# Separate wait for the identity, and the query stacks cleared in eight pieces during the first norm

## The chip, the cores and the metric

One Trainium2 chip, all eight of its cores. They run the same program without exchanging anything: each computes 256 of the 2048 rows of the output, and keeps for itself what it needs of the whole sequence (1024 tokens of one of the two batches). The metric is the device time of the slowest core, in microseconds; a time below is the median of several executions where nothing else is said.

## The reference

A small transformer stack on x of shape (2, 1024, 128), 16 heads of 8 channels:

```python
x = x + attn_a(layernorm(x))   # causal, keys and values from a latent of 32 through an exact gelu, with biases
x = x + moe(layernorm(x))      # 64 experts in 8 groups, 4 groups and then 6 experts picked, one shared expert
x = x + attn_b(layernorm(x))   # scores times exp(-0.01 |t - s|), no causal mask
x = x + moe(layernorm(x))
```

The part that the change touches is the first line, up to the scores:

```python
xn = (x - mean) / sqrt(var + 1e-5)
q  = xn @ Wq + bq
kv_latent = gelu(xn @ Wkd + bkd); lat = kv_latent[..., :32] + kv_latent[..., 32:]
kv = lat @ Wku + bku
```

## The kernel before

The program is a row of phases, each a block in which the five engines run their own lists; a block ends when all of them are done. The phases are norm 1, projection 1, attention 1, norm 2, experts 1, norm 3, projection 2, attention 2, norm 4, experts 2. Within a block the engines wait for each other by semaphores, in the order in which the lines stand for each engine; SP issues the DMAs, and all of them go through one hardware queue.

Norm 1 (`norm_phase` with `start`). SP issues two DMAs for the halves of x (512 tokens each, L233), then the eight weights of the dictionary `first`, the identity ahead of the others and bv last (L235, each counts 16 on `first_loaded`), then seven weights of `later` and x once more in the core's own order (L237, L238). VectorE takes the statistics of each half (L252, L256) and adds eps (L258). GpSimd raises to the power -1/2 (L297), VectorE makes the shift (L263). The first half of xn is written by ScalarE (L349), the second by VectorE (L269, four instructions of 128x128, scale and shift read from `ve`). VectorE's order is statistics 0, statistics 1, shift 0, shift 1 and then the second half. GpSimd starts with two memsets of `v_group` (L291 and L292), which are needed only by the attention. TensorE waits until all of `first` has landed, and then transposes xn in eight pieces (L332) with the identity; ScalarE copies the result to xnT (L357). The phase is used three times more without `start`, for norms 2 to 4.

Projection 1 (`project_first`). TensorE makes the two halves of the latent for two chunks of 512 tokens (L425), then 16 jobs on a ring of four banks: eight of q (L434, f32) and eight of k (L439, f16), and the values at last (L444). ScalarE applies gelu and takes the high part of each job (L469). VectorE scales wq and the biases (L476, L477, waited for by TensorE's first q job), splits the latent weights (L480) and converts every job to f16 (L494) into q_flat or k_stack, and places the values (L500). The query stack `q_stack` holds each head's rows in a tensor of their own with zeros in the rows of the other heads. So GpSimd clears all of it with one memset (`clear`, L374 and L375; 8192 columns of 4 bytes) and SP, once that is done and a group of q_flat is ready, copies the rows of the four heads of that group by DMA (L418, 16 in all). SP waits for the copies at the end.

Attention 1 starts with scores of q_stack and k_stack for the maxima of the rows (L1001), after a wait for the `later` weights. The second projection has a clear of its own, of another tensor (L692), which SP waits for in the same way.

Of the kernel before, what the change touches and what calls it, by code (L numbers as in the profile page):

```python
# [17 lines left out]
ALU = mybir.AluOpType  # L18
# [6 lines left out]
D = C // H  # L25
# [4 lines left out]
HG = 4  # L30
# [55 lines left out]
def kernel_program(nc, ins, spread, out):  # L86
    with ExitStack() as whole:
# [10 lines left out]
        def phase(label, scope, like=None):  # L98
            phases[label] = Phase(nc, whole, scope, label, phases.get(like))
            return phases[label]  # L100
# [18 lines left out]
        w = {key: keep(f"w_{key}", shape, dt) for group in (first, later) for key, (_, shape, dt) in group.items()}  # L119
        x_tok = keep("x_tok", [P, KT, C], F32)  # L120
        v_group = keep("v_group", [P, KT, NG, HG, 32], F32)
        wh = keep("wh", [P, PAIRS + 1, 3 * P], F16)
        wl = keep("wl", [P, PAIRS + 1, 3 * P], F16)
        first_loaded, later_loaded, second_loaded = (
            whole.enter_context(nc.semaphore(s)) for s in ("first_loaded", "later_loaded", "second_loaded"))
        attn_first = keep("attn_tok", [P, KT, NG, HG, D], F32)

        with ExitStack() as layer:
            def lb(s, shape, dt):  # L130
                return layer.enter_context(nc.sbuf_tensor(s, shape, dt))
            q_stack = lb("q_stack", [P, NG, HG, T], F16)
            k_stack = lb("k_stack", [P, NG, T], F16)
            with ExitStack() as scope:
                x_first = scope.enter_context(nc.sbuf_tensor("x_first", [P, KT, C], F32))
                xnT = scope.enter_context(nc.sbuf_tensor("xnT_1", [P, T], F32))
                q_flat = scope.enter_context(nc.sbuf_tensor("q_flat", [P, NG, T], F16))
                with ExitStack() as norm:
                    norm_phase(nc, phase("norm1", norm), x_first, KT, w, xnT, bank,
                               start=(ins["x"], ins["x_own_order"], x_tok, v_group, first_loaded,  # L140
                                      [(w[k], first[k][0]) for k in first], later_loaded,
                                      [(w[k], later[k][0]) for k in later]))
                project_first(nc, phase("project1", scope), w, xnT, v_group, q_flat, q_stack, k_stack, bank)
            with ExitStack() as scope:
                attention_phase(nc, phase("attention1", scope), CausalScores(w, q_stack, k_stack), w, v_group,
                                attn_first, bank, later=(later_loaded, len(later)),
                                aside=(ins["experts"], wh, wl, x_tok))
        w |= {key: keep(f"w_{key}", shape, dt) for key, (_, shape, dt) in second.items()}
        with ExitStack() as layer:
            xh, xl = (layer.enter_context(nc.sbuf_tensor(s, [P, T], F16)) for s in ("xh", "xl"))  # L150
            score = layer.enter_context(nc.sbuf_tensor("score", [P, KT, E], F32))
            with ExitStack() as scope:
                xnT = scope.enter_context(nc.sbuf_tensor("xnT_2", [P, T], F32))
# [37 lines left out]
def norm_phase(nc, ph, x, tiles, w, xnT, bank, halves=None, attention=None, start=None):  # L191
# [24 lines left out]
    def part(k):  # L216
        return slice(per * k, per * (k + 1))
# [6 lines left out]

    with nc.Block() as block:  # L225
        if start:
            x_in, x_own_order, x_tok, v_group, first_loaded, first, later_loaded, later = start

            @block.sync
            def _(sp):  # L230
                x_tiles = x_in.rearrange("(t p) c -> p t c", p=P)
                for k in range(chunks):
                    sp.dma_start(x[:, part(k), :], x_tiles[:, part(k), :]).then_inc(x_loaded[k], 16)  # L233
                for dst, src in first:
                    sp.dma_start(dst.ap(), src).then_inc(first_loaded, 16)  # L235
                for dst, src in later:
                    sp.dma_start(dst.ap(), src).then_inc(later_loaded, 16)  # L237
                sp.dma_start(x_tok[:, :, :], x_own_order.rearrange("(t p) c -> p t c", p=P)).then_inc(later_loaded, 16)  # L238
# [47 lines left out]

        @block.gpsimd
        def _(pool):
            if start:

                nc.gpsimd.memset(v_group[:, :, :, :, D:D + 1], 1.0)  # L291
                nc.gpsimd.memset(v_group[:, :, :, :, D + 1:], 0.0)  # L292
            pool.wait_ge(preset, 1)
            for k in range(chunks):

                pool.wait_ge(var_ready, k + 1)
                nc.gpsimd.tensor_tensor(ve[:, 2, part(k)], ve[:, 0, part(k)], ve[:, 1, part(k)], ALU.pow)\  # L297
                    .then_inc(rstd_ready, 1)

        @block.tensor  # L300
        def _(pe):
            if attention:
                attn_tok, wo = attention

                def turn(k):
                    for t in some(k):
                        last = nc.tensor.transpose(bank(k % 2)[:, columns(t)],
                                                   attn_tok[:, t].rearrange("p g h d -> p (g h d)"), ident[:, :])
                    last.then_inc(attn_turned, 1)
                for k in range(chunks):  # L310
                    turn(k)
                for k in range(chunks):

                    pe.wait_ge(attn_ready, k + 1)
                    for t in some(k):
                        last = nc.tensor.matmul(bank(2 + k % 2)[:, columns(t)], attnT[:, t * P:(t + 1) * P], wo[:, :],
                                                start=True, stop=True)
                    last.then_inc(out_ps, 1)
            elif start:
                pe.wait_ge(first_loaded, 16 * len(first))  # L320

            def logits(k):

                pe.wait_ge(xnT_ready, k + 1)
                for t in some(k):
                    last = nc.tensor.matmul(bank(LOGITS + k)[:, t % per * E:(t % per + 1) * E], xnT[:, t * P:(t + 1) * P],
                                            w["gate"][:, :], start=True, stop=True)
                last.then_inc(logits_ps, 1)
            for t in range(tiles):

                pe.wait_ge(xn_ready[t // per], t % per + 1)
                nc.tensor.transpose(bank(4 + t // per)[:, columns(t)], xn[:, t, :], ident[:, :]).then_inc(turned, 1)  # L332
                if halves and t % per == per - 1 and t >= per:
                    logits(t // per - 1)
            if halves:
                logits(chunks - 1)
# [37 lines left out]
def clear(nc, stack):  # L374
    return nc.gpsimd.memset(stack[:, :, :, :].rearrange("p s h t -> p (s h t)").bitcast(U32), 0)  # L375

def project_first(nc, ph, w, xnT, v_group, q_flat, q_stack, k_stack, bank):

# [10 lines left out]
    RING = 4  # L392
    taken = ph.sb("high_of_low_rows", [P, RING, BANK], F16)
    (scaled, weight_high, weight_split, gelu_ps, gelu_ready, lat_ready, lat_taken, lat_split, qk_ps, taken_ready,
     stacked, v_ps, placed, cleared) = ph.sem(
        "scaled", "weight_high", "weight_split", "gelu_ps", "gelu_ready", "lat_ready", "lat_taken", "lat_split", "qk_ps",
        "taken_ready", "stacked", "v_ps", "placed", "cleared")
    jobs = [(o, g, k) for o in range(2) for g in range(NG) for k in range(chunks)]
    factors, stacks = w["factors"], (q_flat, k_stack)

# [1 line left out]
        return slice(k * BANK, (k + 1) * BANK)  # L402

    with nc.Block() as block:
        @block.gpsimd
        def _(pool):

            clear(nc, q_stack).then_inc(cleared, 1)

        @block.sync  # L410
        def _(sp):
            sp.wait_ge(cleared, 1)
            for g in range(NG):

                sp.wait_ge(stacked, (g + 1) * chunks)
                for h in range(HG):
                    rows = slice(PITCH1 * h, PITCH1 * (h + 1))
                    sp.dma_start(q_stack[rows, g, h, :], q_flat[rows, g, :]).then_inc(placed, 16)  # L418
            sp.wait_ge(placed, 16 * NG * HG)

        @block.tensor
        def _(pe):
            for k in range(chunks):
                for part in range(2):
                    nc.tensor.matmul(bank(2 * k + part)[0:LROWS, :], w["wkd"][:, part, :], xnT[:, chunk(k)],  # L425
                                     start=True, stop=True).then_inc(gelu_ps, 1)
# [20 lines left out]

        @block.scalar
        def _(act):
            nc.scalar.activation(wku_high[:, :], w["wku"][:, :], ACT.Copy, scale=factors[0:LROWS, MLATW:MLATW + 1])\  # L450
                .then_inc(weight_high, 1)
            for k in range(chunks):
# [20 lines left out]

        @block.vector
        def _(dve):
            nc.vector.tensor_scalar(wq[:, :, :], w["wq"][:, :, :], QS, None, ALU.mult).then_inc(scaled, 1)  # L476
            nc.vector.tensor_scalar(bias[:, :], w["qk_bias"][:, :], QS, None, ALU.mult).then_inc(scaled, 1)  # L477
            dve.wait_ge(scaled, 2)
# [1224 lines left out]
```

## Time and profile before

| | us |
|---|---|
| median of 3 runs | 537.78 (537.71 to 539.4) |
| the profiled execution, its own time | 539.66 |
| its span on the slowest core (core 3) | 537.9 |
| spans of the eight cores | 531.1 to 537.9 |

| engine, core 3 | busy us | share |
|---|---|---|
| TensorE | 438.3 | 81% |
| VectorE | 346.2 | 64% |
| ScalarE | 305.5 | 57% |
| GpSimd | 200.5 | 37% |

The busy shares are means over ten phases with different limits. The change works in the first 42 us, norm 1 and projection 1, and is read from the timeline there. A row of the timeline gives start and duration of a run of like instructions, the engine, the line, output and inputs, how many there are, and in brackets how long the engine had been idle and what ended that.
### The profile page before, as it was taken

How to read it: one execution, taken by the hardware profiler on the slowest of the kernel's cores; microseconds unless marked ns; L12 is line 12 of the kernel's file. 1: busy time of each engine (PE TensorE's matmuls, PEld its weight loads, DVE VectorE, ACT ScalarE, POOL GpSimd, SP SyncE). 2: the span in 40 equal slices, each digit the busy share in tenths (PEclk: the TensorE clock that was granted, in tenths of full speed). 3: DMA queues.
4: the chain of work that ended last, by engine and by line, in shares of the span. 5: the costliest groups of instructions: out<-in, count | busy, mean ns of one | idle time of the engine just before them, and what ended most of it. 6: DMA issues, size and time to landing. Idle time of an engine off the chain costs nothing. (4 is left out here: it accounts for less than half of the span.)

```text
span 537.9 us, 7978 instructions; the slowest of 8 cores (531.1 to 537.9 us)
## 1 busy us (share of the span) xinstructions
PE 438.3 (81%) x2615; PEld 209.3 (39%) x2615; DVE 346.2 (64%) x945; ACT 305.5 (57%) x562; POOL 200.5 (37%) x235
## 2 busy tenths in 40 slices
PE   0777699999888566999999999967466898865996
PEld 0322123334222253344444444423232544433885
DVE  3699999999600247597665656645787888116664
ACT  2480059989898434455455544535624865854564
POOL 3501004586764210355555555543400110210554
PEclk9987589999999967799999999996965999995898
DMA  4432002313200005300000000000010000000000
GB/s 118 130 78 89 1 1 67 108 49 104 76 0 1 0 2 155 87 1 1 0 1 1 2 0 1 0 1 1 1 39 0 1 2 1 1 2 0 2 1 12
DMA packets 9465, 15.32 MB, mean 28 GB/s; under 512 B 2096, under 2 KB 6576, under 8 KB 9104
## 3 DMA queue, kind: packets, MB, share of 16 engines
q1 hardware_dynamic: 9424, 14.81, 9.8%
q8 instruction: 21, 0.34, 0.3%
q14 instruction: 20, 0.16, 0.1%
HBM read 13.06 MB, written 0.13 MB: 25 GB/s over the span
## 5 line engine op out<-in xcount | busy, mean ns | idle before, releaser
L1080 ACT ACTIVATE prob_attention<-ps 128x512 f32<-128x512 f32 (+1 forms) x224 | 115.0, 592 | 56.4 <-PE ps L1026 55.9
L1580 POOL TENSOR_TENSOR hl_moe<-hidden_moe,hh_moe 128x512 f16<-128x512 f32 (+1 forms) x99 | 98.8, 998 | 100.5 <-ACT hh_moe L1426 99.4
L1426 ACT ACTIVATE hh_moe<-hidden_moe 128x512 f16<-128x512 f32 (+1 forms) x99 | 55.4, 559 | 83.7 <-DVE hidden_moe L1546 81.7
L1546 DVE TENSOR_TENSOR hidden_moe<-ps,gated_moe 128x512 f32<-128x512 f32 (+1 forms) x96 | 57.9, 603 | 62.1 <-DVE gated_moe L1538 48.5
L1001 PE MATMUL ps<-k_stack,q_stack 128*128 128x512 f16 (+3 forms) x304 | 83.9, 356 | 14.8 <-DVE k_stack L1194 3.6
L1026 PE MATMUL ps<-q_stack,k_stack 128*128 128x256 f16 (+3 forms) x352 | 73.0, 301 | 4.0 <-ACT prob_attention L1080 3.2
L1223 POOL TENSOR_SCALAR_AFFINE_SELECT prob_attention<-prob_attention 128x512 f32<-128x512 f32 x48 | 29.5, 635 | 121.9 <-ACT prob_attention L1080 121.9
L1255 PE MATMUL ps<-xl,wh 128*128 128x512 f16 (+1 forms) x198 | 71.0, 358 | 1.7 <-PEq L225 1.7
L1256 PE MATMUL ps<-xh,wl 128*128 128x512 f16 (+1 forms) x198 | 70.7, 357 | 0.0
L1257 PE MATMUL ps<-xh,wh 128*128 128x512 f16 (+1 forms) x198 | 70.6, 357 | 0.0
L1172 DVE TENSOR_REDUCE half_max_attention<-ps 128x1 f32<-128x512 f32 x96 | 62.5, 685 | 1.2 <-PE ps L1001 0.7
L1040 PE MATMUL ps<-prob_attention,v_group 128*32 128x256 f32 (+3 forms) x704 | 57.9, 435 | 5.7 <-ACT o_sum_attention L1055 4.3
L1538 DVE SCALAR_TENSOR_TENSOR gated_moe<-ps,act_g_moe 128x512 f32<-128x512 f32 (+1 forms) x96 | 57.0, 594 | 0.6 <-PE ps L1257 0.2
L1178 DVE CUSTOM_DVE_ANT_0 junk_attention<-ps,w_causal 128x128 bf16<-128x128 f32 (+3 forms) x128 | 54.7, 485 | 4.0 <-PE ps L1001 3.1
L1444 ACT ACTIVATE act_g_moe<-ps 128x512 f32<-128x512 f32 (+1 forms) x99 | 50.5, 510 | 4.6 <-PE ps L1257 4.6
L1001 PEld LDWEIGHTS ps<-k_stack,q_stack 128*128 128x128 f16 x304 | 26.6, 103 | 65.5 <-DVE half_max_attention L1178 25.6
L1026 PEld LDWEIGHTS ps<-q_stack,k_stack 128*128 128x128 f16 x352 | 30.3, 99 | 39.8 <-ACT prob_attention L1080 29.0
L1201 DVE RECIPROCAL inverse_attention<-ps 128x16 f32<-128x16 f32 (+1 forms) x12 | 2.8, 236 | 59.0 <-PE ps L1013 59.0
L1255 PE MATMUL ps<-hl_moe,wh 128*128 128x512 f16 (+1 forms) x99 | 34.6, 350 | 2.8 <-POOL hl_moe L1580 2.8
L1381 PE MATMUL ps<-comb_moe,w_pick 128*128 128x512 f16 (+1 forms) x96 | 33.9, 353 | 1.2 <-ACT comb_moe L1430 1.2
L1256 PE MATMUL ps<-hh_moe,wl 128*128 128x512 f16 (+1 forms) x99 | 34.6, 349 | 0.0
L1257 PE MATMUL ps<-hh_moe,wh 128*128 128x512 f16 (+1 forms) x99 | 34.6, 349 | 0.0
(150 smaller groups left out, 553.9 us busy)
## 6 DMA issues: line engine op xcount, KB each, us to landing
raw_weights_attention<-in_experts SPq DMA_DIRECT2D x11, 576.0 KB, 3.7
w_pick<-in_pick SPq DMA_DIRECT2D x1, 1024.0 KB, 14.6
q_stack<-q_flat SPq DMA_DIRECT2D x16, 64.0 KB, 2.0
w_k_decay<-in_k_decay SPq DMA_DIRECT2D x1, 960.0 KB, 10.9
w_b_wu<-in_b_wu SPq DMA_DIRECT2D x1, 864.0 KB, 7.4
x_first<-in_x SPq DMA_DIRECT2D x2, 256.0 KB, 4.0
x_tok<-in_x_own_order SPq DMA_DIRECT2D x1, 512.0 KB, 16.1
w_b_wq<-in_b_wq SPq DMA_DIRECT2D x1, 512.0 KB, 4.7
```

The lines of the kernel that those rows point to most:

```text
L1001: last = nc.tensor.matmul(at[:, col:col + k1 - k0], scores.q(g, h)[:, i * P:(i + 1) * P], scores.k(g, h)[:, k0:k1], start=True, stop=True)
L1026: last = nc.tensor.matmul(dst[:, col:col + q1 - q0], scores.k(g, b)[:, j * P:(j + 1) * P], scores.q(g, b)[:, q0:q1], start=True, stop=True)
L1040: last = nc.tensor.matmul(bank(O_BANK + half)[32 * h:32 * h + 32, q0 - half * BANK:q1 - half * BANK], v_group[:, jv, g, h, :], prob[:, (g ...
L1080: nc.scalar.activation(prob[:, n % PROBS, h, 0:width], bank(S_BANKS + t % ST_BANKS)[:, 0:width], ACT.Exp, scale=scores.scale).then_inc(exp ...
L1172: last = nc.vector.tensor_reduce(maxima[:, places[0]:places[0] + 1], at[:, 0:width].rearrange("p (i w) -> p i w", w=width), AX.X, ALU.max)
L1255: nc.tensor.matmul(dst, high_w, low, start=first, stop=False)
L1256: nc.tensor.matmul(dst, low_w, high, start=False, stop=False)
L1257: return nc.tensor.matmul(dst, high_w, high, start=False, stop=last)
L1426: nc.scalar.activation(hh[:, u % RING, :], hidden[:, u % RING, :], ACT.Copy).then_inc(high_done, 1)
L1538: nc.vector.scalar_tensor_tensor(out=gated[:, u % RING, :], in0=bank(UP + u % 2)[:, 0:width], scalar=1.0 / (XS * WS), in1=act_g[:, u % RIN ...
L1546: nc.vector.tensor_tensor(hidden[:, u % RING, :], turn_bank("P", u)[:, 0:width], gated[:, u % RING, :], ALU.mult)\
L1580: nc.gpsimd.tensor_tensor(hl[:, u % RING, :], hidden[:, u % RING, :], hh[:, u % RING, :], ALU.subtract)\
```

## The change

One semaphore is added for the identity, `ident_loaded`; the first of the eight loads counts on it, the other seven on `first_loaded`. The transposes of norm 1 wait for `ident_loaded` alone. TensorE, ScalarE and VectorE wait for the seven others at the head of projection 1.

The memset of `q_stack` goes from projection 1 to norm 1, in eight pieces of two heads each (1024 columns of 4 bytes): five ahead of the first power, one behind the first power, two behind the second. The two memsets of `v_group` go behind them. The semaphore `cleared` of projection 1 goes away with SP's wait for it; the end of the norm's block stands between the clears and the copies now. Projection 2 keeps its clear.

```diff
@@ kernel_program
-        first_loaded, later_loaded, second_loaded = (
-            whole.enter_context(nc.semaphore(s)) for s in ("first_loaded", "later_loaded", "second_loaded"))
+        ident_loaded, first_loaded, later_loaded, second_loaded = (
+            whole.enter_context(nc.semaphore(s)) for s in ("ident_loaded", "first_loaded", "later_loaded", "second_loaded"))
...
-                project_first(nc, phase("project1", scope), w, xnT, v_group, q_flat, q_stack, k_stack, bank)
+                project_first(nc, phase("project1", scope), w, xnT, v_group, q_flat, q_stack, k_stack, bank,
+                              (first_loaded, 16 * (len(first) - 1)))
@@ norm_phase
-                for dst, src in first:
-                    sp.dma_start(dst.ap(), src).then_inc(first_loaded, 16)
+                for n, (dst, src) in enumerate(first):
+                    sp.dma_start(dst.ap(), src).then_inc(first_loaded if n else ident_loaded, 16)
...
         @block.gpsimd
         def _(pool):
+            def clear_some(n0, n1):
+
+                for n in range(n0, n1):
+                    g, h = divmod(2 * n, HG)
+                    clear(nc, q_stack[:, g:g + 1, h:h + 2, :])
             if start:
-
+                clear_some(0, 5)
+            pool.wait_ge(preset, 1)
+            for k in range(chunks):
+
+                pool.wait_ge(var_ready, k + 1)
+                nc.gpsimd.tensor_tensor(ve[:, 2, part(k)], ve[:, 0, part(k)], ve[:, 1, part(k)], ALU.pow)                    .then_inc(rstd_ready, 1)
+                if start:
+                    clear_some(5 + k, 6 + 2 * k)
+            if start:
                 nc.gpsimd.memset(v_group[:, :, :, :, D:D + 1], 1.0)
                 nc.gpsimd.memset(v_group[:, :, :, :, D + 1:], 0.0)
-            pool.wait_ge(preset, 1)
-            for k in range(chunks):
-
-                pool.wait_ge(var_ready, k + 1)
-                nc.gpsimd.tensor_tensor(ve[:, 2, part(k)], ve[:, 0, part(k)], ve[:, 1, part(k)], ALU.pow)\
-                    .then_inc(rstd_ready, 1)
...
-                pe.wait_ge(first_loaded, 16 * len(first))
+                pe.wait_ge(ident_loaded, 16)
@@ project_first
-        @block.gpsimd
-        def _(pool):
-
-            clear(nc, q_stack).then_inc(cleared, 1)
-
         @block.sync
         def _(sp):
-            sp.wait_ge(cleared, 1)
...
         def _(pe):
+            pe.wait_ge(*first)
...
         def _(act):
+            act.wait_ge(*first)
...
         def _(dve):
+            dve.wait_ge(*first)
```

## Rows read from the trace of the kernel before

**Rows 1.** The page's first line: span of the slowest core, spans of all.

```profile
span 537.9 us, 7978 instructions; the slowest of 8 cores (531.1 to 537.9 us)
```

**Rows 2.** The list of the cores: span and mean granted clock.

```profile
core 4: 534.7 us, clock 0.902
```

**Rows 3.** Timeline of core 3, 0 to 17 us.

```profile
0.80 0.31 POOL L291 MEMSET v_group<- 128x128 f32 x1 [0.29 <-POOLq L1695]
...
0.97 2.60 POOL L292 MEMSET v_group<- 128x2944 f32 x1
...
5.20 0.17 DVE L258 TENSOR_SCALAR ve_norm<-mv_norm 128x4 f32<-128x4 f32 x1
...
5.52 1.01 POOL L297 TENSOR_TENSOR ve_norm<-ve_norm 128x4 f32<-128x4 f32 x1 [1.95 <-DVE ve_norm L258]
...
7.31 0.17 DVE L258 TENSOR_SCALAR ve_norm<-mv_norm 128x4 f32<-128x4 f32 x1
...
7.56 1.01 POOL L297 TENSOR_TENSOR ve_norm<-ve_norm 128x4 f32<-128x4 f32 x1 [1.03 <-DVE ve_norm L258]
...
7.58 1.65 ACT L349 ACTIVATE xn_norm<-x_first,ve_norm 128x128 f32<-128x128 f32 x4 [5.50 <-DVE ve_norm L263]
...
8.81 1.11 DVE L269 TENSOR_SCALAR xn_norm<-x_first,ve_norm 128x128 f32<-128x128 f32 x4
...
15.05 1.97 PE L332 MATMUL ps<-w_ident,xn_norm 128*128 128x128 f32 x8 [15.05 <-DMA w_bv<-in_bv]
```

**Rows 4.** Timeline of core 3, 17 to 46 us.

```profile
17.92 6.92 POOL L375 MEMSET q_stack<- 128x8192 uint32 x1 [9.35 <-POOLq L225]
...
17.96 6.23 PE L425 MATMUL ps<-xnT,w_wkd 128*96 128x512 f32 x8 [0.94 <-PEq L225]
17.96 7.16 DVE L476 TENSOR_SCALAR wq_scaled_project<-w_wq 128x512 f32<-128x512 f32 x1 [8.04 <-PEq L225]
...
20.60 0.28 PEld L425 LDWEIGHTS ps<-xnT,w_wkd 128*96 128x96 f32 x1 [0.57 <-issue]
21.46 0.28 PEld L425 LDWEIGHTS ps<-xnT,w_wkd 128*96 128x96 f32 x1 [0.57 <-issue]
...
25.26 7.74 PE L434 MATMUL ps<-xnT,wq_scaled_project 128*128 128x512 f32 x16 [1.06 <-DVE bias_scaled_project L477]
...
29.39 9.91 SPq L418 DMA_DIRECT2D q_stack<-q_flat  x16
...
41.45 4.21 PE L1001 MATMUL ps<-k_stack,q_stack 128*128 128x128 f16 x14 [2.65 <-PEq L404]
```

**Rows 5.** Timeline of core 0, 0 to 46 us.

```profile
9.84 1.97 PE L332 MATMUL ps<-w_ident,xn_norm 128*128 128x128 f32 x8 [9.84 <-DMA w_bv<-in_bv]
...
36.24 4.17 PE L1001 MATMUL ps<-k_stack,q_stack 128*128 128x128 f16 x14 [3.28 <-PEq L404]
```

**Rows 6.** Timeline of core 4, 0 to 46 us.

```profile
13.29 1.97 PE L332 MATMUL ps<-w_ident,xn_norm 128*128 128x128 f32 x8 [13.29 <-DMA w_bv<-in_bv]
...
39.69 4.20 PE L1001 MATMUL ps<-k_stack,q_stack 128*128 128x128 f16 x14 [3.29 <-PEq L404]
```

**Rows 7.** DMA issues of core 3: size and us from issue to landing.

```profile
w_ident<-in_ident SPq DMA_DIRECT2D x1, 64.0 KB, 3.8
```

**Rows 8.** Groups by shape, GpSimd, core 3: the second projection's clear; busy us, mean ns.

```profile
L375 POOL MEMSET q_stack<- 128x2048 uint32 x1 | 1.8, 1804 | 3.0 <-POOLq L225 3.0
```

**Rows 9.** Timeline of core 3 in the second projection, 376 to 390 us.

```profile
383.43 2.30 POOL L697 TENSOR_TENSOR plain_project<-lat_raw_project,plain_high_project 96x1024 f16<-96x1024 f32 x1 [0.76 <-ACT plain_high_project L622]
...
384.97 3.10 DVE L657 TENSOR_TENSOR sides<-lat_sides_project,side_high_project 96x1024 f16<-96x1024 f32 x1 [0.55 <-ACT side_high_project L609]
385.70 1.29 POOL L689 TENSOR_TENSOR q_flat<-q_value_project,high_of_low_rows_project 128x256 f16<-128x256 f32 x2
```

**Rows 10.** Timelines of core 1 and core 2: TensorE's latent products.

```profile
13.76 5.25 PE L425 MATMUL ps<-xnT,w_wkd 128*96 128x512 f32 x8 [0.94 <-PEq L225]
...
13.75 6.31 PE L425 MATMUL ps<-xnT,w_wkd 128*96 128x512 f32 x8 [0.94 <-PEq L225]
```

More of the change, by code:

```diff
@@ L139, in kernel_program @@
                     norm_phase(nc, phase("norm1", norm), x_first, KT, w, xnT, bank,
-                               start=(ins["x"], ins["x_own_order"], x_tok, v_group, first_loaded,
+                               start=(ins["x"], ins["x_own_order"], x_tok, v_group, q_stack, ident_loaded, first_loaded,
                                       [(w[k], first[k][0]) for k in first], later_loaded,
                                       [(w[k], later[k][0]) for k in later]))
-                project_first(nc, phase("project1", scope), w, xnT, v_group, q_flat, q_stack, k_stack, bank)
+                project_first(nc, phase("project1", scope), w, xnT, v_group, q_flat, q_stack, k_stack, bank,
+                              (first_loaded, 16 * (len(first) - 1)))
             with ExitStack() as scope:
@@ L226, in norm_phase @@
         if start:
-            x_in, x_own_order, x_tok, v_group, first_loaded, first, later_loaded, later = start
+            x_in, x_own_order, x_tok, v_group, q_stack, ident_loaded, first_loaded, first, later_loaded, later = start
             @block.sync
@@ L375, in clear, with project_first @@
     return nc.gpsimd.memset(stack[:, :, :, :].rearrange("p s h t -> p (s h t)").bitcast(U32), 0)
-def project_first(nc, ph, w, xnT, v_group, q_flat, q_stack, k_stack, bank):
+def project_first(nc, ph, w, xnT, v_group, q_flat, q_stack, k_stack, bank, first):
     chunks = T // BANK
@@ L394, in project_first @@
     (scaled, weight_high, weight_split, gelu_ps, gelu_ready, lat_ready, lat_taken, lat_split, qk_ps, taken_ready,
-     stacked, v_ps, placed, cleared) = ph.sem(
+     stacked, v_ps, placed) = ph.sem(
         "scaled", "weight_high", "weight_split", "gelu_ps", "gelu_ready", "lat_ready", "lat_taken", "lat_split", "qk_ps",
-        "taken_ready", "stacked", "v_ps", "placed", "cleared")
+        "taken_ready", "stacked", "v_ps", "placed")
     jobs = [(o, g, k) for o in range(2) for g in range(NG) for k in range(chunks)]
```

## The prediction

> **What bounds the kernel now.** I read the views in this order. First the page and the list of cores: the span of the profiled execution is 537.9 us and belongs to core 3, while the same program takes 531.1 us on core 0 and 534.7 us on core 4 [rows 1, 2]. The kernel's time is that of the slowest core, so the question is what makes core 3 late. Then the timeline of its first 18 us: TensorE's first transposes (L332) start at 15.05 us, and the row names a DMA, the one of w_bv, as what ended the wait, although their data had long been there: ScalarE writes the first half of xn from 7.58 to 9.23 us and VectorE the second from 8.81 to 9.92 us [rows 3]. On core 0 the same transposes start at 9.84 us, on core 4 at 13.29 us [rows 5, 6]. The first scores of the attention (L1001) start at 41.45 us on core 3, 36.24 us on core 0 and 39.69 us on core 4 [rows 4 to 6], which is 26.4 us after the first transpose on each of them (41.45 - 15.05, 36.24 - 9.84, 39.69 - 13.29). What is left of the span behind that start is 496.5, 494.9 and 495.0 us [rows 1, 2, 4 to 6]. So the landing of the last of eight weight loads goes into the time one to one, and most of the difference of the cores is made there.
>
> Next the timeline of the projection on core 3 [rows 4]. TensorE works from 17.96 us for 6.23 us on the latent products (L425) and then waits 1.06 us until L434 can start at 25.26 us. The releaser is VectorE's scaling of the bias, behind L476, which has taken 7.16 us for 128x512 elements. The reason stands in the row above: the memset of q_stack (L375) on GpSimd runs from 17.92 to 24.84 us, and L476 ends 0.28 us after it. A VectorE tensor_scalar from SBUF to SBUF in f32 stood still while GpSimd wrote. From L434's start to the attention it is 16.2 us (41.45 - 25.26), filled by VectorE's 16 conversions and by SP, which issues the 16 copies of q_stack in 9.91 us; both need L434's first results and nothing else. The part behind keeps its length.
>
> **The change, part by part.** (a) *Transposes wait for the identity alone.* The identity is issued at about 1.85 us as the third DMA and lands 3.8 us later [rows 7], at about 5.7 us, ahead of the first xn. The 5.1 us between 9.92 and 15.05 are no longer waited for by the transposes. The same wait, for the seven other loads, now stands at the head of the projection on TensorE, ScalarE and VectorE. Nothing is queued behind it but the projection itself, and it cannot end before 15.05 us on core 3 (9.84 on core 0, 13.29 on core 4). Taken alone it bounds the start of L425 at 15.05 instead of 17.96 us.
>
> (b) *The eight clears on GpSimd.* Two sizes of that memset give the price: 6.92 us for 8192 columns and 1.80 us for 2048 [rows 4, 8], so 0.834 ns a column and 0.10 us on top. A piece of 1024 columns takes 0.95 us, and in a row 0.91 us apart (the memsets L291 and L292 start 0.17 us apart for 128 columns, 0.06 us more than the columns take [rows 3]). GpSimd's order in the norm becomes: five pieces from 0.80 us to 0.80 + 4 x 0.91 + 0.95 = 5.4 us; the power L297 (1.01 us); one piece; the second L297; two pieces; and behind them the memsets of v_group, which stood first before (0.17 + 2.60 us [rows 3]).
>
> What they do to VectorE is not shown by the trace in this place, so I bound it. Lower bound nothing: the rows of L258 and L269 are then as before, and GpSimd is through at 8.57 + 1.9 + 2.8 = 13.2 us. Upper bound: VectorE waits for the end of every GpSimd instruction in a row. I take the upper bound, because its rows are nearest. L476 is the same operation as L258 and L269 (tensor_scalar, f32, SBUF to SBUF), and it waited 6.9 us. And in the second projection L657 was issued at 384.97 us while L697 ran on GpSimd until 385.73; it ended at 388.07, although its 1024 columns take about 1.1 us: it had waited for the two L689 behind L697 too, up to 386.99 us [rows 9] (the same 3.10 us on all eight cores). A waiting VectorE instruction was not let in between GpSimd instructions that follow each other.
>
> By that, on core 3: L258 of the first half, due at 5.20, waits for the fifth piece (5.4), so the first L297 starts at 5.7 instead of 5.52 and ends at 6.7. The sixth piece runs to 7.65, and L258 of the second half, due at 7.31, waits 0.35 us for it. It drags the shift, ScalarE's half (now 7.95 to 9.6) and the second L297 (now 7.9 to 8.9). L269 is due at 9.15, but from 8.9 GpSimd has 2 x 0.93 + 0.17 + 2.60 = 4.6 us in a row, until 13.5 us. L269's four take 1.11 us, up to 14.6; the last transpose ends 0.42 us later, and the copy by ScalarE with the end of the block takes 0.94 us (15.05 + 1.97 to 17.96 [rows 3, 4]). L425 starts at **16.0 us** on core 3, behind the loads' 15.05, which costs nothing then; and at about the same 16.0 us on every core, since GpSimd's chain is the same everywhere. That is 2.0 us earlier on core 3 (17.96), as early as before on core 4 (13.29 + 2.9 = 16.2) and 3.3 us later on core 0 (9.84 + 2.9 = 12.7 [rows 5]), whose span had 6.8 us to spare.
>
> (c) *The projection without the memset.* VectorE's scaling takes about 0.4 us and lies under L425. L434 follows L425 at once. L425 took 5.25 us on core 1 and 6.31 us on core 2 [rows 10], the ends of the eight cores. The spread is TensorE's clock: L425's weight loads, and so its eight matmuls, stand 0.85 us apart (20.60 to 21.46), 6.83 us in all if it stayed so, while L434's sixteen take 7.74 us, 0.48 us each [rows 4], about half. By that pace this is the step from the level of 1.2 GHz to that of 2.4 GHz (the page's slices don't show it this early). With n instructions at 0.85 and the rest at 0.43 us, 5.25 to 6.31 us answer to a step 3.6 to 5.8 us into L425. After the change four transposes stand ahead of it instead of eight in a row, so I take 6.0 us, bounds 5.25 and 6.83. The old gap from L425's start to L434's was 7.30 us; the new one is 6.05: 1.25 us saved, bounds 0.45 and 2.0.
>
> (d) *SP* loses its wait for the memset, which was over at 24.84 us, 4.5 us ahead of the first copy: nothing. SP's issues in the norm keep their order; one of them counts on another semaphore: nothing. The norms and projections of the second half of the program issue what they issued before: nothing.
>
> **The sum** on the profiled execution: attention starts at 16.0 + 6.05 + 16.2 = 38.25 us in place of 41.45, and it does so on all cores; behind it the slowest keeps 496.5 us as core 3 has them, so the span is 534.8 us, 3.1 us less. That execution took 539.66 us for its span of 537.9, 1.76 us more, so 536.5 us. The median of the runs shown is 537.78 us, 1.9 us under the profiled one. With the same 1.76 and 496.5 us it answers to a slowest core whose loads land at 13.2 us instead of 15.05. After the change that landing is hidden behind GpSimd's chain, so the time is 536.5 us also there. Against the median the gain is only 1.3 us, 0.24%, although 3.1 us go from the profiled execution.
>
> **The rule weighed.** The Trainium skill, page "SBUF — State Buffer", section "Who interferes with whom", says that VectorE in a mode with two ports and GpSimd share a pair of ports under a lock, held for the whole instruction, and that the second to issue is fully blocked until the first finishes. By L476's row the trace agrees. Read to the letter, the lock would be free after each piece, which is rival 2 below; L657's row [rows 9] speaks against that.
>
> **The rivals.**
> 1. *VectorE isn't held by the pieces* (L269 reads its two scalars from SBUF, L476 had immediates, so it may run otherwise). Then the block ends with GpSimd at 13.2 + 0.3 us, and L425 starts at 13.5 us or with the loads (13.2 to 15.05), say 14.0: 14.0 + 6.05 + 16.2 + 496.5 + 1.76 = 534.5 us, 533.8 to 535.8.
> 2. *VectorE gets the ports after the first piece in the way and keeps them for its four instructions*: L269 from 9.85 to 11.0 us, GpSimd's end goes to 14.6, L425 starts at 14.9: 535.4 us. If GpSimd slips in between the four, the last still waits for the 2.60 us memset, and it comes out as forecast.
> 3. *Slower: TensorE's clock stays at the lower level through L425 and into L434*, since the last four transposes and L425 come after a gap of 4 us. L425 then takes 6.83 us (+0.8). Each of L434's jobs takes 1.7 us instead of 0.86, against VectorE's 1.25 us a job, so the first comes 0.85 us late and each following one adds 0.45 us. From about two slow jobs on the total passes before's 537.8 us; with four it is 536.5 + 0.8 + 0.85 + 3 x 0.45 = 539.5 us, over 0.3% slower, and with all eight some 541.5. Against it: on all eight cores the step came within 5.8 us of L425's start, by the reckoning of (c).
> 4. *It doesn't do what it says*: the transposes could wait for something else, as for an identity that lands behind x under load; with the copies then as late as 15 us nothing but (c) is left, some 1.25 us, 536.5 to 538.4 us.
>
> **Numbers.** Forecast 0.60 (its own range 535.3 to 537.6), rival 1 0.18, rival 2 0.10, rival 3 0.07, rival 4 0.05. The likeliest gives 536.5 us. From low to high, 534.3 to 538.2 us leaves out the lower half of rival 1 and most of rival 3. A measurement of this kernel can tell about 0.3% (1.6 us) from no change: faster means under 536.2. Of the forecast a third lies there (0.20), of rival 1 all (0.18), of rival 2 most (0.08), of rival 4 little (0.01): 0.47. Slower means over 539.4: rival 3's upper half and stray cases, 0.06. Same: 0.47.
>
> **What would show it.** In the profile after: transposes of the first half from about 8.2 us; L258 with a duration above its 0.17 us in at least one half; L269's first instruction some 4 us long, ending just behind the memset L292's end at about 13.5 us; L425 at 16.0 us on every core, whatever its loads do; L476 at about 0.4 us; no wait between L425 and L434; L434 to attention 16.2 us. Wrong would be: L269 at 1.11 us in all (rival 1), L425 of 6.8 us followed by L434 instructions 0.85 us apart (rival 3), or spans of the cores that still differ by 6.8 us.

## The result, and the profile after

The changed kernel takes 536.52 us (median of 20 runs), the kernel before 537.65 us on the same chips. The ratio is 0.9976, with an interval of 0.9968 to 0.9984: 1.3 us less, clear of zero and under the 0.3% that was called the bound of "same". The forecast was 536.5 us. Two of the terms behind it missed, and cancelled. Three of the changed kernel's 20 runs were slow ones (548.1 to 592.0 us), in which some cores had a lower granted clock; the medians in this text are over all runs, the ratios and their intervals leave such runs out, and without them the median of experiment 1 would be 533.66 us.

The page's head and the list of the cores, after. They answer to [rows 1, 2]:

```profile
span 534.9 us, 7984 instructions; the slowest of 8 cores (532.1 to 534.9 us)
```

```profile
core 0: 532.4 us, clock 0.901
core 1: 534.2 us, clock 0.895
core 2: 534.9 us, clock 0.905
core 3: 534.6 us, clock 0.895
core 4: 532.7 us, clock 0.901
core 5: 533.4 us, clock 0.895
core 6: 533.4 us, clock 0.895
core 7: 532.1 us, clock 0.898
```

The spread of the cores fell from 6.8 to 2.8 us. The fastest core did not gain: 531.1 us before, 532.1 us now. What the change did is best seen in the norm of one core. The timeline of core 3, 0 to 17 us (start us, duration us, engine, line; L259 is the old L258, L301 the old L297, L270 the old L269, L340 the old L332, L428 the old L425; L383 is the clear). It answers to [rows 3, 4]:

```profile
0.80 4.50 POOL L383 MEMSET q_stack<- 128x1024 uint32 x5 [0.29 <-POOLq L1700]
...
5.48 1.01 POOL L301 TENSOR_TENSOR ve_norm<-ve_norm 128x4 f32<-128x4 f32 x1 [0.17 <-DVE ve_norm L259]
...
6.43 0.95 POOL L383 MEMSET q_stack<- 128x1024 uint32 x1
...
7.49 1.02 POOL L301 TENSOR_TENSOR ve_norm<-ve_norm 128x4 f32<-128x4 f32 x1
...
8.10 1.54 PE L340 MATMUL ps<-w_ident,xn_norm 128*128 128x128 f32 x4 [8.10 <-ACT xn_norm L357]
8.45 1.84 POOL L383 MEMSET q_stack<- 128x1024 uint32 x2
...
8.73 4.92 DVE L270 TENSOR_SCALAR xn_norm<-x_first,ve_norm 128x128 f32<-128x128 f32 x4
...
10.40 2.60 POOL L306 MEMSET v_group<- 128x2944 f32 x1
13.13 1.12 PE L340 MATMUL ps<-w_ident,xn_norm 128*128 128x128 f32 x4 [3.49 <-DVE xn_norm L270]
...
15.19 1.14 PE L428 MATMUL ps<-xnT,w_wkd 128*96 128x512 f32 x1 [0.94 <-PEq L226]
```

The first four transposes start at 8.10 us behind ScalarE's half, before the last load has landed (w_bv at 10.3 us on this core). So part (a) does what it says. The other four start at 13.13 us. The row names VectorE's L270, and L270's row shows why: four instructions that took 1.11 us before take 4.92 us. The first was issued to VectorE at 8.73 us, 0.3 us after GpSimd had begun its last two pieces, and the transpose that needs its result starts 0.13 us after the last memset of v_group has ended (10.40 + 2.60 = 13.00). The latent products (L428) start at 15.19 us here, and between 15.04 and 15.28 us on all eight cores. Before, they started between 12.75 and 17.96 us.

The projection, on core 2, the slowest one. It answers to [rows 4]:

```profile
15.18 6.14 PE L428 MATMUL ps<-xnT,w_wkd 128*96 128x512 f32 x8 [0.94 <-PEq L226]
15.18 0.43 DVE L481 TENSOR_SCALAR wq_scaled_project<-w_wq 128x512 f32<-128x512 f32 x1 [1.62 <-PEq L226]
...
21.16 7.64 PE L437 MATMUL ps<-xnT,wq_scaled_project 128*128 128x512 f32 x16
...
37.25 4.07 PE L1006 MATMUL ps<-k_stack,q_stack 128*128 128x128 f16 x14 [3.28 <-PEq L412]
```

The scaling of wq takes 0.43 us instead of 7.16, and L437 (the old L434) has no wait in front of it: 5.98 us from the latent products to the q products instead of 7.30. From there to the attention it is 16.1 us (37.25 - 21.16), 0.1 us less than before.

### The profile page after: what moved, and what is told of

It is laid out like the page before. It is cut to its first block and busy times, and to the rows that moved or that the text cites. A ratio compares the mean times of both kernels' runs of the same rounds, so it can differ in the third digit from the quotient of the medians.

```text
span 534.9 us, 7984 instructions; the slowest of 8 cores (532.1 to 534.9 us)
## 1 busy us (share of the span) xinstructions
PE 439.7 (82%) x2615; PEld 209.7 (39%) x2615; DVE 343.3 (64%) x945; ACT 305.3 (57%) x562; POOL 200.9 (38%) x242
## 6 DMA issues: line engine op xcount, KB each, us to landing
w_k_decay<-in_k_decay SPq DMA_DIRECT2D x1, 960.0 KB, 10.3
```

## The experiments

The theory after the result: the wait for the loads is gone, and a wait of VectorE for GpSimd's memsets has taken its place, the same on every core. Each kernel below is given with its ratio to the kernel before, from runs on its own chip.

**1. The identity alone.** Only the first part of the change; the memset of the query stack stays in the projection, in one piece. The code below is shown against the kernel before.

```diff
-                pe.wait_ge(first_loaded, 16 * len(first))
+                pe.wait_ge(ident_loaded, 16)
...
+            pe.wait_ge(*first)
```

> The first part of the change alone: the transposes wait for the identity, the one memset of the query stack stays in the projection. Theory (the 16 us at which the projection starts after the change are GpSimd's chain in the norm, not the loads): without the pieces in the norm L269 takes 1.1 us again, the norm ends at about 11.4 us, the latent products start at 11.4 us or with the landing of the loads (10 to 15 us), the memset runs from 11.4 to 18.3 us and is over before the latent products are (6 us long), so L434 starts 6.0 to 7.3 us after them. Attention starts at 34 to 38 us depending on the core, and the time is 534.3 to 535.5 us: faster than the changed kernel, ratio to before 0.994 to 0.996. Rival (the memset's place is what made the gain): L434 waits as before 7.3 us behind its latent products on every core, and the time is that of the changed kernel or worse, 536.4 to 537.7 us.

Measured: 534.06 us, ratio 0.9928 (0.9901 to 0.9955). That is 2.3 us below the changed kernel of experiment 6, which ran on another chip (2.4 us by the ratios). The timeline of its slowest core, core 3:

```profile
8.33 2.39 PE L333 MATMUL ps<-w_ident,xn_norm 128*128 128x128 f32 x8 [8.33 <-ACT xn_norm L350]
...
8.92 1.11 DVE L270 TENSOR_SCALAR xn_norm<-x_first,ve_norm 128x128 f32<-128x128 f32 x4
11.62 6.92 POOL L376 MEMSET q_stack<- 128x8192 uint32 x1 [2.93 <-POOLq L226]
11.66 6.13 PE L427 MATMUL ps<-xnT,w_wkd 128*96 128x512 f32 x8 [0.94 <-PEq L226]
11.66 7.16 DVE L480 TENSOR_SCALAR wq_scaled_project<-w_wq 128x512 f32<-128x512 f32 x1 [1.63 <-PEq L226]
```

L270 takes 1.11 us again and the latent products start at 11.66 us (10.60 to 12.77 on the eight cores). The memset still holds VectorE's scaling up for 7.16 us. On cores whose loads were late it held it less, as it began at the block's start and not with the loads: on core 0 the latent products waited until 12.77 us and L436, the q products, followed 6.0 us later. The theory holds; the time is at least 0.2 us below its range, and the ratio is below its 0.994. The rival, that the place of the memset made the gain, falls.

**2. The clears alone.** The pieces are in the norm; the transposes wait for everything.

```diff
                 pe.wait_ge(ident_loaded, 16)
+                pe.wait_ge(first_loaded, 16 * (len(first) - 1))
```

> The second part alone: pieces in the norm as in the changed kernel, but the transposes wait for all eight loads. By the prediction's step (c) the projection is 1.25 us shorter (7.30 us from latent products to L434 become 6.05), and nothing else is gained: the first transpose of the slowest core is at 13 to 15 us as before, L269 is through by 13.7 us. Time 536.2 to 536.9 us, ratio 0.9965 to 0.9985, about the same as the changed kernel; spans of the cores differ by their landings again, by 3 us and more. Rival (the parts add up): then this one is slower than the changed kernel by what the identity alone brings, over 1.5 us: 538 us, no gain over before.

Measured: 536.74 us, ratio 0.9979 (0.9965 to 0.9993), as expected, and the rival that the parts add up falls. The first transposes come at 11.2 to 13.0 us, L270 takes 4.55 to 4.92 us as in the whole change, and the latent products start at 14.92 to 15.91 us. Alone the identity brings 0.72% and the clears 0.21%; together they bring 0.24 to 0.27%. What the identity opens, the memsets in the norm close.

**3. The memsets of v_group in the projection.** All else is as in the changed kernel.

```diff
@@ norm_phase
-            if start:
-                nc.gpsimd.memset(v_group[:, :, :, :, D:D + 1], 1.0)
-                nc.gpsimd.memset(v_group[:, :, :, :, D + 1:], 0.0)
@@ project_first
+        @block.gpsimd
+        def _(pool):
+            nc.gpsimd.memset(v_group[:, :, :, :, D:D + 1], 1.0)
+            nc.gpsimd.memset(v_group[:, :, :, :, D + 1:], 0.0)
```

> The changed kernel with the two memsets of v_group taken from the end of GpSimd's list in the norm to the projection. If VectorE's L270 is held up by GpSimd's row of memsets (4.9 us instead of 1.1 on seven of eight cores), it is free at 10.3 us, the norm ends at 12.6 us instead of 15.0, and the latent products start at 12.9 us or with the loads. Time 1 to 2 us below the changed kernel's 536.5: 534.5 to 535.7 us. The scaling of wq at the head of the projection then waits for the 2.6 us memset, which lies under the latent products. Rival (loads are the bound as before): nothing is gained, 536.3 to 536.8 us.

Measured: 534.16 us, ratio 0.9932 (0.9912 to 0.9952), a bit more than the range gave. L270 takes 2.21 us on all eight cores and the latent products start at 12.47 to 13.64 us. Its slowest core, core 7:

```profile
8.34 1.83 POOL L380 MEMSET q_stack<- 128x1024 uint32 x2
...
8.61 2.21 DVE L270 TENSOR_SCALAR xn_norm<-x_first,ve_norm 128x128 f32<-128x128 f32 x4
...
12.49 2.59 POOL L413 MEMSET v_group<- 128x2944 f32 x1
12.83 2.53 DVE L483 TENSOR_SCALAR wq_scaled_project<-w_wq 128x512 f32<-128x512 f32 x1 [2.01 <-DMA w_bv<-in_bv]
12.85 6.16 PE L430 MATMUL ps<-xnT,w_wkd 128*96 128x512 f32 x8 [1.43 <-DMA w_bv<-in_bv]
```

The same 2.6 us memset now holds up L483, and that costs nothing, since the scaling is needed only 6 us later. And on five of the eight cores, this one among them, the wait for the landing of w_bv is back in the rows as the last to end.

**4. ScalarE writes both halves.** GpSimd's list is untouched.

```diff
-    by_dve = range(1 if chunks > 1 else 0, chunks)
+    by_dve = () if start else range(1 if chunks > 1 else 0, chunks)
```

> The changed kernel with both halves of the first norm's xn written by ScalarE, none by VectorE; GpSimd's list is left as it is. If VectorE's wait for the shared ports is what holds the second half up, ScalarE (1.65 us a half, after 7.5 us) has it ready at 10.8 us in the middle of the same memsets, and the norm ends with GpSimd at 13.0 us: latent products at 13.3 us or with the loads instead of 15.2. Time 534.3 to 535.3 us. Rival (the memsets hold up whatever writes the SBUF, ScalarE too): ScalarE's instructions get longer than 0.41 us and the latent products stay at 15 us, 536.5 us.

Measured: 534.52 us, ratio 0.9933 (0.9914 to 0.9952), within the range. On its slowest core, core 4, ScalarE's four instructions take 1.65 us in the middle of the memsets, as they do without them:

```profile
8.32 1.84 POOL L383 MEMSET q_stack<- 128x1024 uint32 x2
...
8.60 1.65 ACT L357 ACTIVATE xn_norm<-x_first,ve_norm 128x128 f32<-128x128 f32 x4 [0.23 <-DVE ve_norm L264]
...
10.27 2.60 POOL L306 MEMSET v_group<- 128x2944 f32 x1
```

The memsets hold up VectorE and not ScalarE. The cost of the wait alone is some 1.9 us: the latent products start at 13.2 to 13.7 us instead of 15.2, and now it is the end of GpSimd's list, or the loads, that they start behind.

**5. One piece ahead of the first power.** This asks what the cut in eight brings.

```diff
-                clear_some(0, 5)
+                clear(nc, q_stack)
...
-                if start:
-                    clear_some(5 + k, 6 + 2 * k)
```

> The changed kernel with the query stack cleared in one memset of 6.9 us ahead of the first power, in place of eight pieces around the powers. If the row of memsets up to v_group's end sets the start of the projection, the sum of GpSimd's work is what counts and not its cut: powers from 7.8 to 9.8 us, v_group to 12.6 us, latent products at 14.8 us (15.2 in the changed kernel), time 536.0 to 536.6 us, no difference from the changed kernel. Rival (the pieces let the powers through in time, and this is worth something): ScalarE's half is 2.2 us later, and so is everything: 538.5 us.

Measured: 536.13 us, ratio 0.9974 (0.9961 to 0.9986), within the range and no different from the changed kernel. ScalarE's half comes 1.7 us later (9.14 us), but GpSimd's whole list is done 0.4 us earlier, and the latent products start at 14.80 us on all eight cores. Only the sum of the memsets counts as long as v_group's stand at the end.

**6. The changed kernel once more**, as a reference beside experiments 4, 7 and 8.

> The changed kernel itself once more, as the reference beside the three others of this group, on their chip. Theory (its projection starts behind GpSimd's memsets on every core): latent products at 15.0 to 15.3 us on all eight cores whatever their loads do, VectorE's four instructions of the second half 4.5 to 4.9 us long, 536.1 to 536.8 us. Rival (the equal starts were one execution's luck): starts that differ by over 1 us between cores.

Measured: 536.36 us, ratio 0.9973 (0.996 to 0.9985). The latent products start at 15.04 to 15.49 us; 15.0 to 15.3 was expected, and two cores lie above it. L270 takes 4.91 or 4.92 us on four cores and 4.56 us on the four others (cores 1, 2, 4 and 7), which experiment 9 takes up.

**7. The identity alone, and bv waited for where it is used.** Of the seven loads that the projection waits for, the last is needed only by its last step. The rest is as in experiment 1.

```diff
+            dve.wait_ge(bv_loaded, 16)
             for k in range(chunks):
                 dve.wait_ge(v_ps, k + 1)
```

> The first part of the change alone, as before (one memset of the query stack, in the projection), and bv, the load that lands last, is waited for only by VectorE ahead of placing the values. The latent products then start at 10.6 to 11.7 us on every core, at the end of the norm's block, and L434 7.3 us later, behind the memset and the scaling of wq, on every core. Attention at 34.1 to 35.2 us. Against the identity alone (534.06 us) this takes away only what cores with a late bv lost, under 1 us at the slowest: 533.2 to 534.2 us. Rival (bv matters on the slowest core as in the kernel before): 532.5 us or less.

Measured: 533.46 us, ratio 0.9918 (0.9901 to 0.9936), within the range. The latent products start at 10.33 to 11.63 us, and L434's counterpart 7.30 us later on every core: now the memset in the projection is the bound again, everywhere.

**8. What the runs point to.** v_group's memsets first, as before the change; two pieces of the stack where GpSimd is idle in the norm; six in the projection; bv late.

```diff
             if start:
+                nc.gpsimd.memset(v_group[:, :, :, :, D:D + 1], 1.0)
+                nc.gpsimd.memset(v_group[:, :, :, :, D + 1:], 0.0)
-                clear_some(0, 5)
+                clear_some(0, 2)
...
-                if start:
-                    clear_some(5 + k, 6 + 2 * k)
-            if start:
-                nc.gpsimd.memset(v_group[:, :, :, :, D:D + 1], 1.0)
-                nc.gpsimd.memset(v_group[:, :, :, :, D + 1:], 0.0)
...
+            for n in range(2, 8):
+                g, h = divmod(2 * n, HG)
+                clear(nc, q_stack[:, g:g + 1, h:h + 2, :]).then_inc(cleared, 1)
...
+            sp.wait_ge(cleared, 6)
```

> The version that the runs so far point to: the transposes wait for the identity; v_group's memsets stand first in the norm as before the change, with two pieces of the query stack behind them while GpSimd is idle; the other six pieces stand in the projection, where they lie under the latent products; bv is waited for where it is used. VectorE's L269 keeps its 1.1 us, the latent products start at 10.9 to 11.6 us, the scaling of wq ends 5.9 us later, L434 starts 5.9 to 6.9 us behind the latent products, by TensorE's clock. Attention at 33.2 to 34.7 us, time 532.3 to 533.7 us, ratio 0.990 to 0.9925, about 0.7 us below the kernel of this group that keeps one memset. Rival (six pieces in a row cost VectorE more than one long memset, since it starts again behind each): L434 7.3 us or more behind the latent products, no gain over that kernel.

Measured: **531.92 us**, ratio 0.9888 (0.987 to 0.9905): 1.1% faster than before, the best of all, and 4.4 us below the changed kernel beside it. It came out 0.4 us under its range and 1.5 us below experiment 7, where 0.7 us was expected. Core 7, its slowest:

```profile
8.88 1.12 DVE L271 TENSOR_SCALAR xn_norm<-x_first,ve_norm 128x128 f32<-128x128 f32 x4
...
11.58 5.71 POOL L381 MEMSET q_stack<- 128x1024 uint32 x6 [2.93 <-POOLq L226]
11.62 5.54 PE L433 MATMUL ps<-xnT,w_wkd 128*96 128x512 f32 x8 [0.94 <-PEq L226]
11.62 1.19 DVE L486 TENSOR_SCALAR wq_scaled_project<-w_wq 128x512 f32<-128x512 f32 x1 [1.62 <-PEq L226]
12.73 0.99 DVE L487 TENSOR_SCALAR bias_scaled_project<-w_qk_bias 128x16 f32<-128x16 f32 x1
```

I had expected the scaling to be held for 5.9 us, to the end of the six pieces. It was over after 1.19 us, 0.28 us behind the end of the first piece, and the next instruction was let in behind the second piece. This was so on seven of eight cores (2.08 us on core 2, behind the second piece). By that the latent products alone set the start of the q products, 4.9 to 6.4 us behind theirs instead of 5.9 to 6.9, and the attention starts at 31.7 to 33.6 us instead of 33.2 to 34.7.

**9. v_group's memset in eight.** This asks when a waiting VectorE instruction is let in.

```diff
-                nc.gpsimd.memset(v_group[:, :, :, :, D + 1:], 0.0)
+                for t in range(KT):
+                    nc.gpsimd.memset(v_group[:, t:t + 1, :, :, D + 1:], 0.0)
```

> The changed kernel with its last memset of v_group (2.6 us) cut into eight of about 0.38 us, one a token tile; the same words are written in the same place of GpSimd's list. It tells apart how VectorE gets the ports in a row of GpSimd instructions. Theory A (a waiting VectorE instruction is held until GpSimd's row ends, as the prediction took it): VectorE's four L270 end 1 us behind the last of the memsets, at 14.5 us, 5.4 us and more in all, latent products at 15.6 to 15.8 us, time 536.6 to 537.2 us. Theory B (it can be let in behind any GpSimd instruction, and by chance often is; the 2.6 us memset only made a late chance expensive): the four end at 10.6 to 12.5 us on most cores, the norm ends with GpSimd at 13.3 to 14.0 us, latent products at 13.6 to 14.3 us, time 535.0 to 535.9 us.

Measured: 536.64 us, ratio 0.9966 (0.9955 to 0.9978). Neither theory holds alone; one execution shows both. Core 2, and then core 3, its slowest:

```profile
8.32 1.83 POOL L384 MEMSET q_stack<- 128x1024 uint32 x2
...
8.60 2.42 DVE L270 TENSOR_SCALAR xn_norm<-x_first,ve_norm 128x128 f32<-128x128 f32 x4
10.11 0.47 POOL L305 MEMSET v_group<- 128x128 f32 x1
...
10.43 3.02 POOL L307 MEMSET v_group<- 128x368 f32 x8
```

```profile
8.52 1.84 POOL L384 MEMSET q_stack<- 128x1024 uint32 x2
...
8.81 5.19 DVE L270 TENSOR_SCALAR xn_norm<-x_first,ve_norm 128x128 f32<-128x128 f32 x4
10.30 0.31 POOL L305 MEMSET v_group<- 128x128 f32 x1
10.47 2.88 POOL L307 MEMSET v_group<- 128x368 f32 x8
```

Both cores issue L270 0.28 to 0.29 us after the two pieces began. On core 2 VectorE gets in behind the second piece, and GpSimd's next memset shows it: 0.47 us instead of 0.31. On core 3 it doesn't, and no end of any of the eight short memsets lets it in either; it gets in when the row is over, at 13.4 us. Five cores went the first way (2.41 and 2.42 us) and two the second (5.19 and 5.20 us). On core 7 VectorE got in later than on the five but long before the row's end (2.77 us): the memset of 0.31 us is undisturbed there, the eight short ones take 3.17 us, and the transposes behind L270 start at 11.01 us. The time is in the range of theory A, while on five of eight cores the latent products start as theory B has it (13.78 to 13.94 us). The slowest core decides, so the cut brought nothing that the time shows.

## Why the prediction came out, and where it did not

- *(a), the transposes wait for the identity alone:* right. The first transposes start behind ScalarE's first xn, at 7.4 to 8.4 us, and the loads leave the path of every core.
- *(b), the price of the pieces:* right in size. A piece takes 0.95 us, five in a row 4.50 us (4.6 expected), and L259, 0.17 us before, takes up to 0.50 us in the first half and up to 0.76 us in the second. The first power starts no later than before (5.48 and 5.52 us on core 3), since L259 was due earlier in this execution (4.90 against 5.20 us).
- *(b), VectorE held by the row of memsets:* right as what happens on seven of eight cores in the profiled execution, and what sets the latent products' start on all of them; experiments 3 and 4 show the price by taking it away in two ways. The first of the four L270 takes 4.35 us on core 3, where some 4 us were forecast. **The rule behind it failed.** "A waiting VectorE instruction was not let in between GpSimd instructions that follow each other" was read from one place, L657 [rows 9]. Core 2 of the changed kernel was let in behind the pieces, as were two cores in experiment 2 and four in experiment 6, and L486 of experiment 8 behind the first of six. What made the forecast robust was the 2.60 us memset. Whoever gets in behind the pieces has two of the four done when it starts, waits for it with the others, and gains only 0.27 us: from the start of the two pieces to L428 it is 6.46 us on core 2 (8.72 to 15.18) and 6.74 us on core 3 (8.45 to 15.19), and the same two values come back in experiment 6. That L428 starts at the same time on both is chance, as core 2's pieces began 0.27 us later.
- *The start of the latent products, 16.0 us:* **mis-sized**, it was 15.2. The forecast let GpSimd's list end at 13.5 us instead of 13.0, since it took L259's and L301's delays too long by 0.4 us. It also took 1.11 us for L269's four behind the memset and 0.42 us from there to the end of the last transpose. Measured on core 3 are 0.65 us (13.00 to 13.65) and 0.60 us (to 14.25), so that it is 2.2 us from the memset's end to the latent products (13.00 to 15.19) instead of 2.5.
- *(c), the projection:* right. From latent products to q products 5.2 to 6.5 us on the eight cores, 5.98 on the slowest, 6.05 forecast (the latent products themselves take 5.34 to 6.68 us). The q products to the attention: 16.1 us, 16.2 forecast.
- *What is left behind the attention's start, 496.5 us:* **mis-sized**. It is 497.65 us on core 2 and 497.6 us on core 3, though 494.8 us on cores 0 and 7. The attention started at 37.25 us instead of the 38.25 of the sum, and 1.2 us came back behind it. The two errors cancel; the sum of 534.8 us met the span of 534.9 us in part by luck.
- *(d), SP and the rest:* nothing showed, as said.
- *The median as a case of its own:* right. It was inferred from the times that the loads of a usual run's slowest core land at 13.2 us. In the ten other profiled executions (after, and the nine experiments) the latest w_bv landed at 12.5 to 13.6 us, so 15.05 us was the exception. The gain against the median is 1.1 to 1.8 us in all three comparisons of the changed kernel or its twin (0.9976, 0.9973, and 0.9979 for the clears alone), not the 3 us between the two profiled executions.
- *Rivals 1 and 2* would have given 534.5 and 535.4 us. Rival 1's time is what experiments 3 and 4 reach by taking VectorE's wait away (534.16 and 534.52). Rival 2's mechanism is seen in part, on one core after, two in experiment 2, four in experiment 6 and six in experiment 9. *Rival 3* did not come: the slowest latent products took 6.68 us, and L437's instructions stand 0.43 us apart. (Its own sum passes 537.8 us with the first slow job, 536.5 + 0.8 + 0.85 = 538.15, and not with the second.) *Rival 4* falls by the first transposes' rows.
- *The page weighed:* the Trainium skill, "SBUF — State Buffer", section "Who interferes with whom", has the shared ports locked for one whole instruction. Experiment 8's rows agree (L486 over 0.28 us behind the first piece's end), and the prediction was wrong to set L657's row against the rule. What the rows add is that the instruction that waits need not be the next to get the ports: on core 3 of experiment 9 it was passed over at every memset's end until the row was over.

Where the 1.2 us behind the attention's start come from is known only in part. The largest part found of the difference between the cores with 497 and with 495 us left lies in the first expert phase. Windows of the timeline of core 3, and then core 7, after (us of the window, busy us of each engine, granted clock, DMA):

```profile
215.00:230.00 15.00, 15.00 (x65) 6.51 (x64) 10.92 (x39) 6.62 (x13) 6.90 (x7) 0.91 0.07 26
```

```profile
215.00:230.00 15.00, 15.00 (x71) 6.79 (x70) 12.41 (x46) 7.05 (x13) 7.56 (x7) 1.00 0.05 19
```

On core 3 the granted clock is at its lower level for part of this stretch and TensorE gets 65 products done instead of 71. From the experts' first memset to the next stack's clear it takes 164.3 us there (201.22 to 365.48) and 162.9 us on core 7 (201.03 to 363.96). So 1.3 of the 2.8 us between them lie there, 0.5 us ahead of it and 1.0 us behind it. The same two groups, 494.3 to 495.0 us and 496.6 to 497.8 us, are seen in all eight profiles in which the q products need not wait for a single long memset; in the three others (before, and experiments 1 and 7) the cores lie anywhere from 494.2 to 497.3 us. In both profiles of the changed kernel, here and in experiment 6, the six cores with 494.7 to 494.9 us left are those whose latent products took longest, 6.33 to 6.68 us; the ten others took 5.08 to 6.14 us and have 496.6 to 497.7 us left. By the reckoning of (c) that duration tells when the granted clock rises in the projection, so the timing of the clock is a lead. What puts a core in the one group or the other was not tried.

## What to carry to other kernels

A wait that is moved off the slowest core's path shows what is next on all cores: here it was worth 3.9 us alone (0.72% of 538), and 2.4 us of that were lost again (0.27% are left in experiment 6) by putting memsets where VectorE's tensor_scalar instructions wait for GpSimd. Put GpSimd's memsets where it is idle and VectorE has nothing to do, or where what VectorE does is not needed yet; the same 2.6 us memset cost about 2 us at the end of the norm and nothing at the head of the projection. And where eight cores run the same program, look at how far their starts lie apart before counting a stall's whole length on the profiled core.

## What the runs showed of the hardware that was not expected

A VectorE tensor_scalar that meets a row of GpSimd memsets is let in at the end of one of them, or only when the row is over. With like issue times (0.28 to 0.29 us into the row) both happened on one chip in one execution: 2.4 us on five cores, 2.8 us on one, 5.2 us on two. Six pieces at the head of a block let it in behind the first on seven of eight cores. In the norm, behind a power, it was never let in behind the first of two pieces in any profiled execution (L270 took at least 2.21 us). What decides is open. ScalarE was not held at all: 1.65 us for its four in the midst of the same memsets.
